# A gated delta rule over 32 tokens at a time instead of 16, with its matmuls in 32x32 tiles

## What was changed

The block of the chain becomes 32 tokens, so that there are 64 steps in place of 128. The inverse of a 32-token block is joined from the two inverses of 16 with the product of its off-diagonal part: stage t gains 8 groups of 2 x 256 small matmuls (16 columns each) with two ScalarE copies a group, a turned copy of the inverses, and stores and loads through DRAM; stage a keeps the off-diagonal key products in SBUF (nO) and also scales the keys on GpSimd and stores a second copy of them. In stage d the state is dense (16 columns for each head, no block diagonal), and values, state, fade and solve are matmuls on 32x32 tiles of the array, four rows of tiles at a time: 32 + 32 + 16 + 32 a step of 32 tokens, where a step of 16 had 8 + 8 + 4 and, on the average, 4 of the solve. One VectorE copy keeps the whole state, one ScalarE copy the values. The inverses come with two loads a tile in place of 16. The diff is cut; removed lines that are left out stand in the kernel above.

```diff
...
+                g_.tensor_scalar(vs[:, g % 2, :, :, 0:d].rearrange("p j h e -> p (j h) e"),
+                                 xa[:, g % 2].rearrange("p j (h e) -> p (j h) e", e=d), decay[:], 1.0, ALU.mult, ALU.mult).then_inc(k_kept, 1)
+                g_.tensor_scalar(ks[:, g % 2].rearrange("p j c -> p (j c)"), xa[:, g % 2].rearrange("p j c -> p (j c)"), push[:], 1.0, ALU.mult, ALU.mult).then_inc(p_kept, 1)
+                xs = X[:, g * GT:(g + 1) * GT]
+                g_.tensor_tensor(xs, xs, bet[:].unsqueeze(1).to_broadcast([P, GT, D]), ALU.add).then_inc(biased, 1)
...
+            def earlier(g):
+                for r in range(4):
+                    act.wait_ge(g_kept, 4 * g + r + 1)
+                    a.activation(nO[:, g * GT * D:(g + 1) * GT * D].rearrange("p (j r o s) -> p j r o s", j=GT * KC, r=4, o=2)[:, :, r],
+                                 psG[r][:, :, :, 0:C], ACT.Copy, scale=later[:]).then_inc(o_kept, 1)
...
+                sp.wait_ge(x_ready, hf + 1)
+                for b in range(B):
+                    x0 = (b * L + hf * HALF) // WT
+                    sp.dma_start(t1[x0:x0 + HALF // WT].rearrange("x t n -> x (t n)"),
+                                 N[64 * b:64 * b + 64:2, hf].rearrange("p t h i -> p (t h i)")).then_inc(x_stored[hf], 16)
...
+                solved(hf)
+                load_group(4 * hf)
+                load_group(4 * hf + 1)
+                for k in range(4):
+                    m = 4 * hf + k
+                    store_low(m)
+                    if k + 2 < 4:
+                        load_group(m + 2)
...
+            def turn(hf):
+                act.wait_ge(t_ready, hf + 1)
+                a.activation(N[:, hf], Tm[:, hf].rearrange("p j h t -> p t h j"), ACT.Copy).then_inc(x_ready, 1)
+            def keep(m):
+                act.wait_ge(a_done, 4 * (m + 1))
+                a.activation(A[m % 2][:], psA[:, :, 0:D], ACT.Copy, scale=asc[:]).then_inc(a_kept, 1)
+                act.wait_ge(b_done, 4 * (m + 1))
+                if m >= 2:
+                    act.wait_ge(low_stored[m % 2], m // 2 * 64)
+                a.activation(low[m % 2][:], psB[:, :, 0:D], ACT.Copy).then_inc(b_kept, 1)
+            for hf in range(2):
+                turn(hf)
+                for k in range(4):
+                    keep(4 * hf + k)
...
+            pe.wait_ge(padded, 1)
+            for m in range(NM):
+                s = m % 2
+                pe.wait_ge(l_loaded[s], 16 * (m // 2 + 1))
+                if m >= 1:
+                    pe.wait_ge(a_kept, m)
+                for h in range(H):
+                    for k in range(4):
+                        for r in range(4):
+                            cc = (r + k) % 4
+                            at = tile_of(m, cc) * D + h * C
+                            rows = slice(32 * r, 32 * r + 32)
+                            ins = t_.matmul(psA[32 * cc:32 * cc + 32, r, h * C:h * C + C], nO[rows, at:at + 2 * C], later[s][rows, cc, h * C:h * C + C], start=True, stop=True)
+                            if h == H - 1 and k == 3:
+                                ins.then_inc(a_done, 1)
+                pe.wait_ge(f_loaded[s], 64 * (m // 2 + 1))
+                pe.wait_ge(a_kept, m + 1)
+                if m >= 1:
+                    pe.wait_ge(b_kept, m)
+                for h in range(H):
+                    for k in range(4):
+                        for cc in range(4):
+                            r = (cc + k) % 4
+                            at = r * D + h * C
+                            rows = slice(32 * cc, 32 * cc + C)
+                            ins = t_.matmul(psB[32 * r:32 * r + 32, cc, h * C:h * C + C], first[s][rows, at:at + 2 * C], A[s][rows, r, h * C:h * C + C], start=True, stop=True)
+                            if h == H - 1 and k == 3:
+                                ins.then_inc(b_done, 1)
...
-                    for cc in range(CT):
-                        sp.dma_start(tbd[C * cc:C * cc + C, i % 2, b, cc], src[C * cc:C * cc + C]).then_inc(t_loaded[i % 2], 16)
...
             for i in range(NI):
+                for w in range(NS):
+                    n = NS * i + w
+                    if n < NN - 1:
+                        dve.wait_ge(s_done, 4 * (n + 1))
+                        v.tensor_copy(S[:].rearrange("p b (f q) e -> p (b f) (q e)", f=2), psS[:, :, 0:2 * d]).then_inc(s_kept, 1)
+                    if w == 0 and i >= 2:
+                        of_output(i - 2)
+                    if w == 1 and i >= 3:
+                        of_residual(i - 3)
+                    if w == 3 and i >= 1:
                         output(i - 1)
...
+            for p in range(NS):
+                keep_x(p)
             for i in range(NI):
+                for w in range(NS):
+                    n = NS * i + w
+                    act.wait_ge(u_done, 4 * (n + 1))
+                    if w == 0 and i >= 2:
+                        act.wait_ge(u_stored[i % 2], 64 * (i // 2))
+                    at = 128 * (i % 2) + 32 * w
+                    a.activation(us[:, i % 2, w].rearrange("p q h e -> p h q e"), psUX[:, :, at:at + 2 * d].rearrange("p h (q e) -> p h q e", q=2), ACT.Copy).then_inc(u_kept, 1)
+                    if n + NS < NN:
+                        keep_x(n + NS)
+                    if w == 2 and i >= 2:
+                        normalize(i - 2)
...
+            def solve(p):
+                i, b, q0 = p // NS, p % NS // 2, 2 * (p % 2)
+                if p % NS == 0:
+                    pe.wait_ge(kn_loaded[i % RN], 32 * (i // RN + 1))
+                    pe.wait_ge(t_loaded[i % 2], 32 * (i // 2 + 1))
+                if p >= 1:
+                    pe.wait_ge(x_kept, p)
+                for q in range(2):
+                    for k in range(4):
+                        for r in range(4):
+                            h = (r + k) % 4
+                            hh, rows = 4 * (q0 + q) + h, slice(32 * r, 32 * r + 32)
+                            at = 256 + 64 * (p % 2) + 32 * q
+                            ins = t_.matmul(psUX[32 * h:32 * h + 32, r, at:at + 32], kn[rows, i % RN, b, hh], tr[rows, i % 2, b, :, hh], start=True, stop=True)
+                            if q == 1 and k == 3:
+                                ins.then_inc(x_done, 1)
+            def values(n):
+                i, w = n // NS, n % NS
+                if w == 0:
+                    pe.wait_ge(x_kept, NS * (i + 1))
+                pe.wait_ge(s_kept, n + 1)
+                for q in range(2):
+                    for k in range(4):
+                        for h in range(4):
+                            g = (h + k) % 4
+                            at = 128 * (i % 2) + 32 * w + d * q
+                            rows = slice(32 * h, 32 * h + 32)
+                            ins = t_.matmul(psUX[32 * g:32 * g + 32, h, at:at + d], xt[rows, i % 2, g // 2, 2 * (g % 2) + q, w], S[rows, g // 2, 2 * (g % 2) + q], start=True, stop=True)
+                            if q == 1 and k == 3:
+                                ins.then_inc(u_done, 1)
+            def fade_state(n):
+                for k in range(4):
+                    for h in range(4):
+                        g = (h + k) % 4
+                        rows = slice(32 * h, 32 * h + 32)
+                        ins = t_.matmul(psS[rows, g, 0:2 * d], fade[rows], S[rows, g // 2, 2 * (g % 2):2 * (g % 2) + 2].rearrange("p q e -> p (q e)"), start=True, stop=False, skip_group_check=True)
+                        if k == 3:
+                            ins.then_inc(faded, 1)
+            def state(n):
+                i, w = n // NS, n % NS
+                if w == 0:
+                    pe.wait_ge(kg_loaded[i % 2], 64 * (i // 2 + 1))
+                pe.wait_ge(faded, 4 * (n + 1))
+                pe.wait_ge(u_kept, n + 1)
+                for q in range(2):
+                    for k in range(4):
+                        for g in range(4):
+                            h = (g + k) % 4
+                            rows, at = slice(32 * g, 32 * g + 32), (4 * q + h) * d
+                            ins = t_.matmul(psS[32 * h:32 * h + d, g, d * q:d * q + d], kg[rows, i % 2, w, at:at + d], us[rows, i % 2, w, q, h], start=False, stop=True, skip_group_check=True)
+                            if q == 1 and k == 3:
+                                ins.then_inc(s_done, 1)
+            for p in range(NS + 1):
+                solve(p)
+            for n in range(NN):
+                values(n)
+                if n < NN - 1:
+                    fade_state(n)
+                    state(n)
+                if n + NS + 1 < NN:
+                    solve(n + NS + 1)
...
```

More of the change, by code:

```diff
@@ L134, in constants @@
                 ch.link(v.tensor_scalar(s_t[:, 1:2], s_t[:, 0:1], 1.0, None, ALU.add))
+                v.memset(cN[:], 0.0)
+                v.memset(rw[:, WT - 1:WT], 1.0)
                 ch.link(v.reciprocal(pw[:, 0:1], s_t[:, 1:2]))
[L136 to L143, removed]
```

(231 more changed lines are left out.)

215 lines of the change are left out of this document (89 added, 126 removed).

## The computation

```python
lam = sigmoid(lam_logit); beta = eta * (1 - lam) / d
x_act = tanh(layernorm(x)); static_out = x_act @ W.T
q = k = to_heads(x_act); v = to_heads(static_out)
def step(S, (k_t, v_t, q_t)):            # S: d x d for each head
    S = lam * S
    u = beta * (v_t - S.T @ k_t)
    S = S + outer(k_t, u)
    return S, S.T @ q_t
x = x + layernorm(static_out + o) * gamma + ln_beta
```

## The kernel as it stood

| what | value |
|---|---|
| time, median of 3 | 3111.73 us |
| profiled execution: its time, span of the trace | 3112.34 us, 3110.6 us |
| TensorE (PE) busy, whole span | 2604.7 us (84%) |
| VectorE (DVE) busy, whole span | 2040.7 us (66%) |
| ScalarE (ACT) busy, whole span | 1483.1 us (48%) |
| stage d: TensorE busy between 281 and 757 us | 353.58 us of 476 us |
| state matmuls, L679 / fade, L666 | 101.2 us / 180.0 us busy |

### Its profile

The page is one execution under the profiler, slowest core; times in us unless marked ns, Lnnn a source line. Parts: engine busy times, 40 slices in busy tenths (PEclk is TensorE's granted clock), DMA queues, the critical chain, the costliest instruction groups (busy, mean ns, idle before and its releaser), DMA issues. The chain is left out here.

```text
span 3110.6 us, 54761 instructions
## 1 busy us (share of the span) xinstructions
PE 2604.7 (84%) x19232; PEld 1260.3 (41%) x19232; DVE 2040.7 (66%) x3952; ACT 1483.1 (48%) x1989; POOL 352.5 (11%) x866
## 2 busy tenths in 40 slices
PE   5503777776599999499999999999999999996887
PEld 4403666665365555123323333232332323322666
DVE  6492222323355554499989899898998989972554
ACT  3201323333133332136666666666666666675433
POOL 1300233333111122100000000000000000002000
PEclk9656878888799999579999999999999999998999
DMA  3413212121101121211100101001001001000000
GB/s 128 136 41 82 66 49 68 54 69 33 46 28 41 34 68 53 72 45 28 27 17 28 27 17 28 24 20 29 25 18 29 22 21 28 25 8 6 14 21 21
DMA packets 116946, 124.16 MB, mean 40 GB/s; under 512 B 28753, under 2 KB 96594, under 8 KB 116050
## 3 DMA queue, kind: packets, MB, share of 16 engines
q1 hardware_dynamic: 116690, 120.66, 13.6%
HBM read 74.04 MB, written 46.14 MB: 39 GB/s over the span
## 5 line engine op out<-in xcount | busy, mean ns | idle before, releaser
L1196 DVE TENSOR_REDUCE e_mx<-e_psM 128x1 f32<-128x512 f32 x2048 | 1315.8, 687 | 134.9 <-PE e_psM L1308 128.3
L1283 ACT ACTIVATE e_Pt<-e_psS 128x1024 f32<-128x1024 f32 x1024 | 992.7, 1021 | 530.1 <-PE e_psS L1317 526.8
L1308 PE MATMUL e_psM<-e_XS,e_QS 96*128 96x512 bf16 x2048 | 725.2, 394 | 34.8 <-DMA e_XS<-xp 24.2
L1317 PE MATMUL e_psS<-e_QS,e_XS 128*128 128x512 bf16 x2048 | 612.4, 381 | 16.0 <-issue 14.4
L1328 PE MATMUL e_psO<-e_Pt,e_Vh 128*32 128x512 f32 x4096 | 548.6, 608 | 0.7 <-ACT e_Pt L1283 0.7
L1308 PEld LDWEIGHTS e_psM<-e_XS,e_QS 96*128 96x128 bf16 x2048 | 198.0, 97 | 675.5 <-DVE e_mx L1196 473.2
L1317 PEld LDWEIGHTS e_psS<-e_QS,e_XS 128*128 128x128 bf16 x2048 | 197.8, 99 | 218.0 <-ACT e_Pt L1283 28.3
L566 DVE COPY d_S<-d_psS 16x128 f32<-16x128 f32 x256 | 71.9, 281 | 323.9 <-PE d_psS L679 321.6
L613 ACT ACTIVATE d_S<-d_psS 16x128 f32<-16x128 f32 x256 | 68.7, 268 | 258.7 <-PE d_psS L679 257.3
L666 PE MATMUL d_psS<-d_S,d_fade 128*128 128x128 f32 x1024 | 180.0, 329 | 0.0
L657 PE MATMUL d_psU<-d_S,d_xt 128*32 128x64 f32 x2048 | 66.8, 246 | 125.7 <-DVE d_S L566 125.4
(11 more groups left out here) (212 smaller groups left out, 2396.6 us busy)
## 6 DMA issues: line engine op xcount, KB each, us to landing
e_QS<-qp SPq DMA_DIRECT2D x192, 64.0 KB, 2.5
e_XS<-xp SPq DMA_DIRECT2D x192, 64.0 KB, 2.5
kv<-a_vs SPq DMA_DIRECT2D x8, 1024.0 KB, 5.0
d_kn<-kv SPq DMA_DIRECT2D x32, 256.0 KB, 2.9
d_kg<-kv SPq DMA_DIRECT2D x64, 128.0 KB, 2.6
vx<-m_vst SPq DMA_DIRECT2D x8, 1024.0 KB, 6.7
e_Vh<-vx SPq DMA_DIRECT2D x32, 256.0 KB, 2.7
xp<-m_part SPq DMA_DIRECT2D x24, 256.0 KB, 2.5
```

The costliest lines, as they stand in the source:

```text
L1196: v.reduce_max(mx[r % 2][:, t, q:q + 1], psM[place(t * NQC + q) % MB][:], AX.X).then_inc(max_used, 1)
L1283: a.activation(Pt[kt % 2][:, half * 2 * QC:(half + 1) * 2 * QC], psS[half][:].rearrange("p a c -> p (a c)"), ACT.Exp, scale=float(d) ** -0 ...
L1308: t_.matmul(psM[at % MB][:], QS[r % RING][0:KR, t * P:(t + 1) * P], XS[r % RING][0:KR, q * QC:(q + 1) * QC], start=True, stop=True).then_i ...
L1317: last = t_.matmul(psS[half][:, q], XS[r % RING][:, kt * P:(kt + 1) * P], QS[r % RING][:, q0:q0 + QC], start=True, stop=True)
```

## Expected

Stage d was taken as bound by a serial engine chain, then by TensorE's small-tile issue. Gains of 207 and 8 us, less losses of 120 (stage t) and 5 (stage a), gave 90 us: 3020 us, range 2925 to 3120.

## Measured

New time over old: 1.055, so slower.

The kernel after the change takes 3281.65 us (median of four runs, 3271.19 to 3288.33) against 3109.82 us before in the same series: 1.055 times as long, with a 95% interval of 1.051 to 1.059. The forecast was 3020 us, faster.

A forecast was written before the change was run, and what follows sets the result against it.

The forecast's parts named there:

- A small matmul costs 28 to 42 ns, 34 taken: TensorE's issue of 32x32 tiles, priced from stage a's groups of 128 matmuls taking 3.6 and 5.3 us.
- Stage t, a loss of 120 us: Stage t: ends about 180 us after the first inverse instead of 60, with 4096 matmuls at 34 ns taking 139 us.
- stage a's, where 5 were reckoned: Stage a: loses about 5 us to the extra copies.
- 40 were reckoned for all but the matmuls: Stage t: turned copy, DRAM trip, ScalarE copies between the two products and last stores add some 40 us.
- Stage d, 269 us for 64 steps of 4.2 us: Stage d: 112 matmuls a step, 3.8 us, plus 0.4 us of handoffs; 269 us replaces 476, a gain of 207.
- the 476 us taken for 128 blocks: Stage d before the change: a serial chain through TensorE, ScalarE and VectorE, 3.7 us a block, TensorE busy 354 us.
- the 8 us that fewer first loads were to give back: Start of stage d: its first loads, now few, give back about 8 us more.
- Halving the round trips gains: Stage d: half the round trips, without the wide fade (1.16 us) and four narrow state copies (0.58 us) in each.
- The way to a slower kernel that the forecast named: Issue gap in every group and longer: 50 ns a matmul, 180 us more, about 3200 us; slower by over 0.3%: 0.16.

## Looking back

### Why the prediction was wrong

The forecast was a gain of 90 us; the kernel lost 172. The main cause is that TensorE waits for its own instructions. The change put 11,264 small matmuls (7168 in stage d, 4096 in stage t) in the place of 3072 wide ones in stage d, each four instructions in float32, and after every 256 instructions TensorE stood still, mostly for 2.0 to 2.6 us, in which it waited for no engine and no transfer of the kernel. 64 small matmuls ran in 1.43 us and cost 3.5 to 4.0 us, and the instruction queue moved one packet of 16.4 KB for each such block: 32 packets for 32 blocks of stage t, 110 in the chain of stage d with 112 gaps. Where the same number of matmuls in stage t came from a loop of 16, the gaps after every 256 instructions were gone and the kernel took 3178 us in place of 3282. Where wide matmuls were added into stage t's gaps, 133 us of work, the kernel took 3280 us.

- *A small matmul costs 28 to 42 ns, 34 taken.* This is the step that failed. The numbers came from groups of 128 small matmuls in stage a, each with one gap in it (3.6 and 5.3 us a group). Back to back, 64 matmuls cost about 3.7 us, 58 ns each. 24 ns more on 11,264 matmuls are 270 us, about the 262 us between the forecast and the measured time. In stage a wide matmuls and waits for VectorE stand between the groups; a group shows one gap in 128 matmuls where an unbroken run shows two. Between 40 and 95 us of the kernel before the queue moved 9 packets, and TensorE had only 4 issue gaps there, one for each of four groups. So the forecast took the share of gaps from a place where about half of the refills left none.
- *Stage t, a loss of 120 us.* It was 240 us up to stage d's first matmul, of which 2.5 us are stage a's, where 5 were reckoned. 4096 matmuls at 58 ns are 238 us where 139 were reckoned. The trips through DRAM were undersized too: 27 us from the end of the first inverses (202.9 us) to the first join (230.3), 29 us of waiting for the second half's load and 12 us after the last join are 68 us, where 40 were reckoned for all but the matmuls.
- *Stage d, 269 us for 64 steps of 4.2 us, 0.4 us of it for handoffs between the engines.* A step took 6.85 us, 61 ns a matmul all told. It has 448 matmul and weight-load instructions, 1.75 blocks, and 110 blocks in 432 us are 3.9 us each: the refills fill the step. The handoffs were not what was missing, as the waits named for them are 4 us of the 432. With the operands in bfloat16, which halves the instructions (and the passes through the array), a step took 3.59 us and the kernel 3074 us. Two smaller terms were misread: the 476 us taken for 128 blocks of the kernel before leave out the last four, as the chain ran on to 768.6 us, 487 in all; and the 8 us that fewer first loads were to give back came to about 2 (from the first solve matmul to the first fade 12.4 us before, 10.8 after).
- *Halving the round trips gains.* The runs bear this out as far as they go. The chain fell from 487 to 432 us although refills filled it, and with fewer instructions in both stages (one head's joins in a loop, bfloat16 in the chain) the kernel took 3008 us, 3% below the kernel before. That kernel leaves out the joins of the other heads, and its bfloat16 also halves the passes through the array, which the kernel before was not given; so how much of the 3% the halved chain alone is worth is not shown.
- *The way to a slower kernel that the forecast named* was near the cause: a longer issue gap in every group of 128, at 50 ns a matmul and about 3200 us. It came to two gaps in 128 and 58 ns. A slower kernel was given 16%.
- *Is it the clock?* The granted clock in stage d was 0.50 of full speed (1.2 GHz) where it had been 0.83 in the mean, and 0.50 in stage t. It did not set the time of stage t: 133 us of wide matmuls added into stage t's gaps left the kernel at 3280 us, and the loop of 16 matmuls took 77 us for a half of the join in place of 120 at the same clock. In the bfloat16 run the chain of stage d nearly halved its step at 0.50 as well. Whether a refill would be quicker at the higher clock no run shows.

The Trainium skill, "Runtime: NRT & Kernel Launch", section "Instruction fetch mechanics", says that instructions come in 16 KiB blocks of 256, the next fetched while the current one runs, and that the cost of crossing a block is mostly hidden. The trace agrees on the block: 128 matmul and 128 weight-load records between gaps, and 4.90 MB in 299 packets, 16.4 KB each. On the cost it agrees for the wide matmuls of stage d before the change (47 packets in 476 us, no issue gap), but not for unbroken runs of small ones: there a crossing costs mostly 2.0 to 2.6 us after a block that runs in 1.43 us. The measurement decides.

### What to carry to other kernels

Count TensorE's instructions as well as its work: in these unbroken runs of small matmuls a block of 256 cost about 3.5 us or more, 14 ns an instruction, and a float32 matmul is four instructions where a bfloat16 one is two. By these figures, splitting a wide matmul into tiles of the array pays only while the tiles of one block still hold that much work. A loop was a way around it: from a loop of 16 matmuls a record took 15 to 20 ns, with no gap after every 256 instructions, where unrolled it took 29 (3.7 us for 128). Take the price of a small matmul from an unbroken run of many hundreds, or assume one gap after every 256 instructions; a short burst among wide matmuls shows too few.

### What the runs showed that was not expected

TensorE's clock stayed at its lower level, 0.50, while it was busy 110 us of 120 with wide and small matmuls in turn; the chain of the kernel before, at 74% busy, had 0.83. What would have raised it is left open.

Short instructions of VectorE became long beside GpSimd's new work: in stage a the four-element additions of the variance (L62) took 1126 ns on the mean, before 170, and one scaling in stage t (L436) 7.2 us, before 0.36. The page shows no wait for them. It cost little here; the last product matmul of stage a starts at 135.9 us, before at 133.4.

Stage e took 22 us more in the run with both edits, with TensorE's issue gaps in front of one of its matmuls grown from 16.1 to 32.1 us. Its loop now lies elsewhere in the instruction stream; whether that is the reason was not tried.
